# A residual linear layer with low-rank adapters: the first three pairs of row tiles in a new order

### What is the reference?

```python
B, S = 128, 64; D = DOUT = 1024; RANK, MAX_LORAS = 16, 32
result = einsum('bsd,od->bso', x, base_weight) + base_bias
A, Bw = lora_A_w[adapter_ids], lora_B_w[adapter_ids]
h = einsum('bsd,brd->bsr', x, A)
out = x + result + einsum('bsr,bor->bso', h, Bw)      # float32
```

### What does the change do?

The first two pairs get a layout of their own with 256 columns in `main` and 256 in the answer part of `edge` (288 and 224 before). The panels come in another order, and TensorE takes the left half of the first pair in the blocks that each panel group allows. The second pair's right half is summed in the two `prod` banks, and its transposed `h` goes to the `right` banks, so that the first pair's banks need not be emptied first. The third pair begins with the high products of its right half. The adapter ids, the bias and the masks are handled ahead of the weight, the first adapters are loaded and turned before the later panels, and the tables are made in halves between other work of VectorE. `t1` loses ScalarE's multiplication by 4096; `t2` takes the factor in its own operation, and the additions that use `prod` take it for the other. The third pair and the fourth stand outside the loop. Cut to its core:

```diff
-    PANEL_ORDER = [4, 5, 6, 7, 0, 1, 2, 3]
-    GROUP_ORDER = [2, 3, 0, 1]
+    PANEL_ORDER = [4, 5, 6, 7, 2, 3, 0, 1]
+    GROUP_ORDER = [2, 3, 1, 0]
...
+EVEN = layout(256)
+SKEW = layout(288)
...
+    def lay(p):
+
+        return EVEN if isinstance(p, int) and p < PLAIN else SKEW
...
+        def right_bank(p, t):
+
+            return prod[t] if isinstance(p, int) and p == PLAIN - 1 else right[t]
...
+            sp.dma_start(ids_in[:, :], ids.rearrange("(a n) -> a n", a=1)).then_inc(ids_landed, 16)
+            sp.dma_start(bias_in[:, :], bias.rearrange("(a n) -> a n", a=1)).then_inc(bias_landed, 16)
             load_x(0, 0, True)
             load_w_panel(sp, PANEL_ORDER[1])
-            sp.dma_start(ids_in[:, :], ids.rearrange("(a n) -> a n", a=1)).then_inc(ids_landed, 16)
             load_x(0, 1, True)
             load_w(sp, GROUP_ORDER[1])
             load_w(sp, GROUP_ORDER[2])
-            sp.dma_start(bias_in[:, :], bias.rearrange("(a n) -> a n", a=1)).then_inc(bias_landed, 16)
-            load_w(sp, GROUP_ORDER[3])
             sp.wait_ge(ids_step, 4)
             load_adapters(0, 0, True)
             load_adapters(0, 1, True)
-            load_x(1, 0)
-            load_x(1, 1)
+            load_w(sp, GROUP_ORDER[3])
             sp.wait_ge(bias_split, 2)
             for t in range(2):
                 for half in range(2):
                     sp.dma_start(b_moving[3 * Q + half:3 * Q + half + 1, t, :].bitcast(F32),
                                  b_moving[0:1, half, :].bitcast(F32)).then_inc(bias_moved, 16)
+            load_x(1, 0)
+            load_x(1, 1)
...
+            for n in range(2):
+                pool.wait_ge(w_landed[PANEL_ORDER[n]], 16 * NQ)
+                add_identity(n)
+            pool.wait_ge(bias_split, 1)
+            nc.gpsimd.tensor_tensor(b_moving[0:1, 1, :], bias_in[:, :], b_moving[0:1, 0, :].bitcast(F32),
+                                    ALU.subtract).then_inc(bias_split, 1)
+            for g in range(1, NW // 2):
+                pool.wait_ge(w_landed[2 * GROUP_ORDER[g]], 16 * NQ)
+                for n in (2 * g, 2 * g + 1):
+                    pool.wait_ge(w_plus_i, XB * n)
+                    add_identity(n)
...
+            def plain_edge(p, b, t):
+
+                g = lay(p)
+                pe.wait_ge(a_ready, 2 * p + t + 1)
+                if p > 0:
+                    pe.wait_ge((left_kept, second_ready)[t], p)
+                for k in range(KT):
+                    low = edge_low(g, t, wh, H1_AT, k)
+                for k in range(KT):
+                    multiply(edge[t][:, g.edge_at[t]], xh[:, b, t, k, :], wl1[:, k, g.edge_cols[t]])
+                for k in range(KT):
+                    mm = edge_high(g, b, t, k)
+                mm.then_inc(h_done[t], 1)
+                return low
+
+            def plain_main(p, b, t):
+
+                g = lay(p)
+                for k in range(KT):
+                    low = main_low(g, t, wh, H1_AT, k)
+                for k in range(KT):
+                    main_high(g, b, t, k)
+                for k in range(KT):
+                    multiply(main[t][:, 0:g.main], xh[:, b, t, k, :], wl1[:, k, g.main_cols[t]])
+                return low
+
+            def right_group(t, g):
+
+                cols = slice(2 * P * g, 2 * P * g + 2 * P)
+                high = slice(H2_AT + cols.start, H2_AT + cols.stop)
+                for k in range(KT):
+                    multiply(right[t][:, cols], xh[:, 0, t, k, :], wh[:, k, high], first=g == 0 and k == 0)
+                    mm = multiply(right[t][:, cols], xh[:, 0, t, k, :], wl2[:, k, cols])
+                    multiply(right[t][:, cols], xl[:, t, k, :], wh[:, k, high])
+                if g == 1:
+                    mm.then_inc(wl2_used, 1)
+
+            def plain_right_high(p, b, t):
+                for k in range(KT):
+                    multiply(right_bank(p, t)[:, :], xh[:, b, t, k, :], wh[:, k, H2_AT:H2_AT + HALF], first=k == 0)
+                for k in range(KT):
+                    mm = multiply(right_bank(p, t)[:, :], xh[:, b, t, k, :], wl2[:, k, :])
+                mm.then_inc(wl2_used, 1)
+
+            def plain_right_low(p, t):
+                pe.wait_ge(xl_ready, 2 * p + t + 1)
+                for k in range(KT):
+                    multiply(right_bank(p, t)[:, :], xl[:, t, k, :], wh[:, k, H2_AT:H2_AT + HALF])
+
+            def w_panels_ready(n):
+                by_pool = sum(i < n for i in POOL_PANELS)
+                pe.wait_ge(w_ready, n - by_pool)
+                if by_pool:
+                    pe.wait_ge(w_ready_pool, by_pool)
+
+            w_panels_ready(2)
+            pe.wait_ge(xl_ready, 1)
+            right_group(0, 0)
+            pe.wait_ge(xl_ready, 2)
+            right_group(1, 0)
+            w_panels_ready(4)
+            right_group(0, 1)
+            right_group(1, 1)
+            w_panels_ready(6)
+            plain_edge(0, 0, 0)
+            plain_main(0, 0, 1)
+            w_panels_ready(8)
+            plain_main(0, 0, 0).then_inc(xl_used[0], 1)
+            pe.wait_ge(ident_ready, NQ + 1)
+            turn_h(0, 0, prod[1][0:3 * Q, 0:P])
+            plain_edge(0, 0, 1).then_inc(xl_used[1], 1)
+
+            pe.wait_ge(xh_ready, 4)
+            plain_right_high(1, 1, 0)
+            pe.wait_ge(h_stat_ready, 1)
+            turn_h(0, 1, prod[1][0:3 * Q, P:2 * P])
+            lora(0, 0)
+            plain_right_low(1, 0)
+            lora(0, 1)
+            plain_right_high(1, 1, 1)
+            plain_right_low(1, 1)
+            plain_edge(1, 1, 0)
+            plain_edge(1, 1, 1)
+            pe.wait_ge(first_ready, 1)
+            turn_h(1, 0, right[0][0:3 * Q, 0:P])
+            plain_main(1, 1, 0).then_inc(xl_used[0], 1)
+            turn_h(1, 1, right[1][0:3 * Q, 0:P])
+            lora(1, 0)
+            plain_main(1, 1, 1).then_inc(xl_used[1], 1)
+            lora(1, 1)
...
+                early = isinstance(p, int) and p == PLAIN
                 pe.wait_ge(xh_ready, 2 * p + 1)
+                if early:
+                    pe.wait_ge(xh_ready, 2 * p + 2)
+                    for t in range(2):
+                        for k in range(KT):
+                            right_high(b, t, k)
+                    pe.wait_ge(first_ready, p)
+                    pe.wait_ge(t1_ready, 2)
+                    pe.wait_ge(t2_ready, 2)
+                    pe.wait_ge(t3_ready, 2)
                 product(prod[0][:, :], xh[:, b, 0], wl1).then_inc(p1_done, 1)
                 pe.wait_ge(s2_ready, seven)
+                if early:
+                    pe.wait_ge(second_ready, p)
                 product(prod[1][:, :], s2, t2).then_inc(p6_done, 1)
...
+                        if early:
+                            pe.wait_ge(t4_ready, 2)
...
             turn_w(3)
             low_w(2)
             low_w(3)
+            turn_a(0, 0, True)
+            turn_a(0, 1, True)
+            low_a(0, 0)
+            low_a(0, 1)
             turn_w(4)
             turn_w(5)
             low_w(4)
             turn_w(6)
             turn_w(7)
             low_w(6)
-            turn_a(0, 0, True)
-            turn_a(0, 1, True)
-            low_a(0, 0)
-            low_a(0, 1)
-            dve.wait_ge(bias_split, 1)
-            nc.vector.tensor_tensor(b_moving[0:1, 1, :], bias_in[:, :], b_moving[0:1, 0, :].bitcast(F32),
-                                    ALU.subtract).then_inc(bias_split, 1)
             turn_b(0, 0, True)
             turn_b(0, 1, True)
+            turn_x(1, 0)
             low_b(0, 0, True)
             low_b(0, 1, True)
-            turn_x(1, 0)
             turn_x(1, 1)
-            low_x(1, 1, 0)
             dve.wait_ge(own_spread, 2)
             dve.wait_ge(ones_set, 1)
+            dve.wait_ge(w_ready_pool, len(POOL_PANELS))
+            first_table(0)
             split_h(0, 0)
-            keep_own(0, 0)
+            first_table(1)
+            keep_own(0, 0, prod[1][0:3 * Q, 0:P])
+            low_x(1, 1, 0)
             low_x(1, 1, 1)
             split_h(0, 1)
-            dve.wait_ge(w_ready_pool, len(POOL_PANELS))
-            chunks = [slice(KT // 2 * c, KT // 2 * (c + 1)) for c in range(2)]
-            nc.vector.tensor_tensor(t1[:, chunks[0]], wl2[:, chunks[0]].bitcast(F32), wl1[:, chunks[0]].bitcast(F32),
-                                    ALU.subtract).then_inc(t1_apart, 1)
-            keep_own(0, 1)
-            nc.vector.tensor_tensor(t1[:, chunks[1]], wl2[:, chunks[1]].bitcast(F32), wl1[:, chunks[1]].bitcast(F32),
-                                    ALU.subtract).then_inc(t1_apart, 1)
+            second_table(0)
+            keep_own(0, 1, prod[1][0:3 * Q, P:2 * P])
             turn_a(1, 0)
-            low_a(1, 0)
             turn_a(1, 1)
-            low_a(1, 1)
             turn_b(1, 0)
             turn_b(1, 1)
+            low_a(1, 0)
+            low_a(1, 1)
             low_b(1, 0)
             low_b(1, 1)
-            for c in range(2):
```

(212 more changed lines are left out.)

59 lines of the change are left out of this document (19 added, 40 removed).

### What did one profiled run look like?

One profiled execution on the slowest core, in us unless ns is written; L12 is line 12 of the kernel. 1 busy time (PEld: TensorE's weight loads), 2 busy tenths in 40 slices (PEclk: granted clock), 3 DMA queues, 4 the chain that ended last, 5 costly groups with the idle time before them and its releaser, 6 DMA issues.

```text
span 770.6 us, 14026 instructions
## 1 busy us (share of the span) xinstructions
PE 726.3 (94%) x4192; PEld 646.5 (84%) x4192; DVE 580.1 (75%) x1151; ACT 171.8 (22%) x343; POOL 168.5 (22%) x114
## 2 busy tenths in 40 slices
PE   1697779999999999999999999999999999999997
PEld 1686668888888888888888888888888888988886
DVE  4968768777778877777788777778877777788752
ACT  2442212222122222212222222122222211222200
POOL 5601112221212222121222221212222121222210
PEclk9899799999999999999999999999999999999999
DMA  9845366655575765556666655566665555656431
GB/s 199 157 122 170 66 191 210 200 166 168 148 200 167 201 191 171 169 159 168 181 186 194 189 167 166 148 198 168 200 191 173 168 162 164 185 183 194 146 123 55
DMA packets 123346, 130.27 MB, mean 169 GB/s; under 512 B 12738, under 2 KB 106947, under 8 KB 123332
## 3 DMA queue, kind: packets, MB, share of 16 engines
q1 hardware_dynamic: 122756, 129.57, 58.6%
q10 hardware_dynamic: 576, 0.52, 0.3%
HBM read 79.70 MB, written 50.33 MB: 169 GB/s over the span
## 4 chain that ended last, share of the span: by engine, by line
PE 87%; DVE 5%; SPq 3%; DMA 2%; issue 1%; ACT 1%; POOL 0%; DVEq 0%; ACTq 0%; POOLq 0%
PE prod L555 27%; PE right L555 23%; PE main L555 18%; PE edge L555 17%; DMA w_raw<-in_L_cond_base_weight 2%; SPq L212 1%; PE prod L559 1%; DVE xl L710 1%; DVE t L861 1%; DVE t L868 1%; DVE t L878 0%; DVE b_turned L751 0%; SPq L234 0%; DVE s L725 0%; SPq L227 0%
## 5 line engine op out<-in xcount | busy, mean ns | idle before, releaser
L555 PE MATMUL right<-wh,xh 128*128 128x512 f32 (+1 forms) x528 | 208.6, 395 | 17.0 <-DVE t L797 16.6
L555 PE MATMUL prod<-t,s 128*128 128x512 f32 x720 | 168.8, 390 | 0.7 <-DVE res L898 0.7
L429 POOL TENSOR_TENSOR s<-xl,s 128x1024 fp32r<-128x1024 f32 x30 | 72.2, 2407 | 421.5 <-PE right L555 409.1
L555 PEld LDWEIGHTS prod<-t,s 128*128 128x128 f32 x720 | 135.2, 188 | 29.7 <-DVE res L898 1.1
L555 PE MATMUL main<-wh,xh 128*128 128x288 f32 x512 | 147.2, 296 | 0.0
L555 PE MATMUL edge<-wh,xh 128*128 128x288 f32 x512 | 147.1, 297 | 0.0
L555 PEld LDWEIGHTS right<-wh,xh 128*128 128x128 f32 x528 | 100.4, 190 | 18.2 <-DVE t L797 16.8
L555 PEld LDWEIGHTS edge<-wh,xh 128*128 128x128 f32 x512 | 96.0, 191 | 21.3
L420 POOL TENSOR_TENSOR s<-xh 128x1024 fp32r<-128x1024 f32 x30 | 73.4, 2447 | 142.7 <-PE prod L555 97.0
L555 PEld LDWEIGHTS main<-wh,xh 128*128 128x128 f32 x512 | 95.3, 189 | 0.1
L468 ACT COPY h_low<-edge 128x32 f32<-128x32 f32 x64 | 11.9, 187 | 355.7 <-PE edge L555 355.7
(11 more groups left out here) (82 smaller groups left out, 1041.4 us busy)
## 6 DMA issues: line engine op xcount, KB each, us to landing
x_raw<-in_x SPq DMA_DIRECT2D x256, 128.0 KB, 3.3
out<-res SPq DMA_DIRECT2D x64, 512.0 KB, 2.8
b_moving<-b_bounce SPq DMA_DIRECT2D x192, 128.0 KB, 3.1
b_bounce<-b_split SPq DMA_DIRECT2D x64, 256.0 KB, 2.2
a_raw<-in_L_cond_lora_A_w SPq DMA_DIRECT2D x128, 64.0 KB
b_raw<-in_L_cond_lora_B_w SPq DMA_DIRECT2D x128, 64.0 KB, 1.8
w_raw<-in_L_cond_base_weight SPq DMA_DIRECT2D x12, 256.0 KB, 10.9
w_raw<-in_L_cond_base_weight ACTq DMA_DIRECT2D x4, 128.0 KB, 5.0
```

The costliest lines, as they stand in the source:

```text
L429: nc.gpsimd.tensor_tensor(s4[:, :, :], xl[:, 0].bitcast(F32), s2[:, :, :].bitcast(F32), ALU.subtract).then_inc(s4_ready, 1)
L555: return nc.tensor.matmul(bank, stationary, moving, start=first, stop=last, skip_group_check=True)
```

### How fast was the old version?

| what | value |
|---|---|
| timed, median of three | 773.8 us (773.46 to 773.89) |
| the profiled execution's own time | 772.29 us |
| its span in the trace | 770.6 us |
| TensorE matmul busy | 726.3 us (94%) |
| VectorE busy | 580.1 us (75%) |
| ScalarE, GpSimd busy | 171.8 us (22%), 168.5 us (22%) |
| chain that ended last | TensorE 87%, VectorE 5% |
| eight matmuls with 512 columns of `wl`, `xh` into `prod`, page: 61.2 us for 240 | 8 x 61.2 / 240 = 2.04 us |
| granted TensorE clock, 28 to 40 us | 0.72 |
| granted clock, 60 to 70, 70 to 80, 80 to 90, 90 to 100 us | 1.00, 0.70, 0.79, 0.83 |
| granted clock, 112 to 200 us | 0.98 |

### What did the forecast say?

The prediction took TensorE to bound the kernel, with removable pauses before 112 us. Gains of 18.7 us, a new 3 to 5 us wait and 2 to 3 us back were netted to 18 us: 756 us, range 751 to 764.

### Did it help?

Run time went down by 2.2%.

The changed kernel takes 756.3 us (median of four, 755.57 to 757.2) against 773.85 us before: ratio 0.9775, 95% interval 0.9762 to 0.9787. The profiled execution has a span of 753.9 us (770.6 before).

The account below looks back on a forecast made before the run.

Parts of the forecast that it names:

- 18.7 us won: Before 112 us: gains of 3, 8.3, 2.5, 3.5 and 1.4 us, ahead of what was counted against them.
- 0.5 us at the start: Before the first matmul: two small loads issued ahead of x may add 0.5 us to the 16.3 us wait.
- 3 to 5 us for a new wait: TensorE, early, meets VectorE still busy before the addition that frees a product bank: 3 to 5 us lost.
- 2 to 3 us at the third pair's h: Third pair: TensorE's 3.8 us wait for h shrinks by about 2 to 3 us, its adapters being loaded earlier.
- Nearly every microsecond that goes there leaves the end: First 112 us: TensorE stands still about 35 us; nearly every microsecond removed there shortens the whole run.
- the 8.3 us wait for h: Before the transposed h: VectorE did t3 first; the new order puts that h first, and 8.3 us go.
- the 2.5 us wait for t4: TensorE's wait for t4: 2.5 us go, since only a later product of the third pair wants it.
- 1.4 us from two short h waits: Before 112 us: two short waits of TensorE for h give 1.4 us.
- 3 us off the wait before the first edge product: Before the first edge product: VectorE turns the adapter earlier, taking 3 us off a 5.8 us wait.
- 3.5 us from the clock: After TensorE's pauses, eight matmuls ran slow (3.64 against 2.04 us); two pauses fewer give back about 3.5 us.
- the even layout counts nothing: First two pairs: the layout of 256 columns moves as many columns as before, so no time changes.

### Why was the prediction right, and where its sum was not?

The forecast of 756 us met the measured 756.3 us, and the direction held. The sum behind it did not hold term by term, and that the total fits so well is in part luck. Its own terms don't give the 18 us either: 18.7 us won, less 0.5 us at the start and 3 to 5 us for a new wait, plus 2 to 3 us at the third pair's h, is 15.2 to 18.2 us, 16.7 in the middle, which would be 757 us.

- **The main cause.** VectorE's queue, with all that it waits for, set the date of the third pair's h (114.83 us before, 100.19 after), and the end followed that date; the change took 13.5 us of waits out of it (22.2 us from 16 us on before, 8.7 us after). With 11.3 us of these waits taken out of the kernel before, and the order of TensorE's work kept, it took 760.85 us: 13 of the 17.5 us. The largest part that was tried by itself is that SyncE loads the fourth pair's adapters ahead of the write of the third pair's B: with this alone put back the changed kernel took 763.0 us.
- **"Nearly every microsecond that goes there leaves the end", said of TensorE's pauses.** This step failed. With the 8.3 us wait for h and the 2.5 us wait for t4 attacked by themselves, which the sum priced at about 14 us with the clock, the kernel got only 4 us faster. The wait for t4 went, the one for h shrank to 3.9 us, and TensorE met VectorE's delay again, standing 5.5 us in the third pair behind a copy of ScalarE. These waits were where the delay showed, not what made it. The total came out because the change also shortened VectorE's queue by nearly as much as the sum took for TensorE's pauses (13.5 us). Beyond 2 to 3 us for earlier adapters the sum had not counted on that, and this is where luck came in.
- **A new wait of 3 to 5 us where TensorE, early, meets VectorE; the third pair's h wait 2 to 3 us shorter, its adapters being loaded earlier.** The mechanism was right, the sizes were not. The new wait there is 1.7 us (the 0.7 us for the next addition stood there before), and the h wait went from 3.8 to 1.6 us. But the earlier load, priced at 2 to 3 us, is worth 6.4 us: with the old load order the h wait is 7.0 us, because VectorE's queue comes 6.2 us later.
- **1.4 us from two short h waits.** They are gone (0.4 us for the split h, 1.0 us for the masked h), but TensorE now waits 1.8 us for the second pair's B at the same kind of product, so the short waits there give nothing on balance.
- **3 us off the wait before the first edge product.** Failed: 5.8 us before, 5.3 us after, and the product starts at 36.66 instead of 36.42 us. The adapter is indeed ready earlier (28.4 us), but the product now waits for the sixth panel's low part on GpSimd, which ends at 36.57 us where the prediction took 33.5:

```profile
32.31 1.82 POOL L406 TENSOR_TENSOR w_raw<-w_raw,ident 32x32 f32<-32x32 f32 x8 [6.18 <-DMA w_raw<-in_L_cond_base_weight]
34.21 2.36 POOL L413 TENSOR_TENSOR wl<-w_turned,wh 128x1024 fp32r<-128x1024 f32 x1
```

  GpSimd had to add the identity to the last two panels first, and waited 6.18 us for their load, which the change issues behind the adapters. The low part follows at once (34.21 + 2.36 = 36.57 us). That another order there would help the end was not tried.
- **3.5 us from the clock.** Mis-sized: TensorE's busy time fell by 5.5 us with as many matmuls. Before, the granted clock was 0.57 of full speed from 79.7 to 85 us, behind the 8.27 us pause, and again 0.57 from 115 to 119 us, behind the 3.76 us pause, which the sum had left out of this term; 0.57 is a mean of a stretch that lies mostly at the lower level. After, it is 1.00 in every stretch from 40 us on. The Trainium skill, "TensorE: Matmul & The Clock Gate", Part 1, says that the clock depends on how busy the engine has lately been, with two states of 1.2 and 2.4 GHz; this trace agrees, eight matmuls of one kind taking 3.64 us behind the 2.54 us pause before the third pair and 1.98 us in the fourth.
- **0.5 us at the start.** Measured 0.9 us (first matmul at 17.28 instead of 16.34 us). The x tile is only 0.24 us later; the two subtractions on VectorE that the first matmul waits for took 3.43 instead of 2.58 us while GpSimd made the bias's low part, now moved there. That the one slowed the other is not shown by a run of its own.
- **The rest, about 4 us.** It belongs to what the run with VectorE's waits taken out leaves aside: TensorE's order and banks, but also VectorE's own new order in the first pair and the tables made in halves. With the second pair's right half in the `right` banks (and ScalarE's copies in the order that this needs) the changed kernel took 759.4 us, with the third pair's high right products late 758.0 us. The two may overlap and are not a clean sum. What the block order of the first pair gives by itself stays open, and that the even layout counts nothing, as the prediction had it, was not tried.

### What carries over to other kernels?

When an engine is near full over the run but pauses in its head, its waits can name the queue behind the delay without being the price of it: find the queue that carries the dates, and count what that queue waits for. Here 14 us priced by TensorE's waits were worth 4, since the delay came back where TensorE next met the slower queue, which had not become much shorter. Small things in lightly used queues can weigh as much as a new order of the matmuls: here a load put ahead of a write was worth 6.4 us, and a multiplication on an engine 22% busy 2.3 us.

### What did the runs show of the hardware?

One operation of VectorE took 2.7 times as long when GpSimd worked on a tile of the same size beside it. In the kernel after, this is VectorE's s2 in the third pair and in the fourth, where GpSimd stood idle:

```profile
64.87 3.30 DVE L795 SCALAR_TENSOR_TENSOR s<-xh,s 128x1024 fp32r<-128x1024 f32 x1
...
96.11 1.23 DVE L795 SCALAR_TENSOR_TENSOR s<-xh,s 128x1024 fp32r<-128x1024 f32 x1
```

GpSimd's operation beside the first:

```profile
63.66 3.43 POOL L436 TENSOR_TENSOR s<-xh 128x1024 fp32r<-128x1024 f32 x1 [23.75 <-ACT xh L464]
```

It ends at 67.09 us, and VectorE's ends 1.08 us later, about its usual length: it seems to have waited for GpSimd to end. The Trainium skill, "SBUF — State Buffer", section "SBUF: two separate sides", describes a port pair that these two engines share, held by one of them for a whole instruction; this trace agrees, with 2.1 us lost in the queue that paces. The kernel before has this too (3.25 us, beside a GpSimd operation of 3.38 us), so it is no part of the gain.

The clock fell behind a pause of 2.54 us (before the third pair, in the kernel before). But in the kernel before with only VectorE's split of h put ahead of t3 and the wait for t4 put later, it stayed at 1.00 from 113 to 118 us behind a pause of 3.15 us. And with the second pair's right half in the `right` banks of the changed kernel, pauses of only 1.12 and 1.47 us were followed by 0.53 from 55.4 to 58.7 us: the length of a pause alone did not tell it.
